# A product-key expert layer: the first key tile's similarities and dense products placed among the mixes, the second tile's similarities ahead of the first turn-over, and the first distances shared between two engines

## What was changed

The norm stage gets a new schedule. Group 0's sums, root and scaling follow the first mix, not the second. The two similarity copies of tile 0 stand behind the squares of mixes 2 and 3. The dense products of tile 0 with their GELUs (eight quarters) are spread over mixes 9 to 13, and the loads of expert_down and expert_up are issued from the first mix on. Groups are now 1, 3, 4, 6 and 2 tiles; in the last two ScalarE scales, with a reciprocal by VectorE. VectorE makes a group's sums at one mix and its scaling at the next. The similarities of tile 1 move from behind the first turn-over to the end of the norm stage. In the keyed stage the first two distance sets are shared: ScalarE makes 9 of 16 and VectorE 7, as before only in the last tile. Twenty-two steps of tile 1's selection run before the first spread, and the quotas of the first three steps go from 30 to 25. The semaphore `norm_ready` is new.

```diff
@@ -250,7 +250,7 @@
 ld_mix0 ld_mix1 ld_mix2 ld_mix3 ld_mix4 ld_mix5 ld_mix6 ld_mix7 mixed
 wgr_ready cond_gate x1_turned smx_ready gate_soft
 xb_turned xbt_copied h1_done h1_relu h2_done h2_relu y1_done ys1_ready bcol1_ready
-wkey_done wkey_copied gates_set half_mixed scaled_n n_turned xn_ready
+wkey_done wkey_copied gates_set half_mixed norm_ready scaled_n n_turned xn_ready
 sims_done sims_copied sims_taken picked parts_ready packs_ready packs_turned turn_copied coded lo_places lo_made hot_ready g_done weighed_hid
 hid_done gelu_done out0_done out1_done out_added ld_store
 """.split()
@@ -1263,13 +1263,20 @@
 
 SIMILAR_AT = (2, 3)
 TURN_AT = 4
-FIRST_QUOTA = (30, 30, 30, 200)
+FIRST_QUOTA = (25, 25, 25, 200)
 NEXT_QUOTA = (20, 20, 3, 200)
 LATER_QUOTA = (0, 0, 0, 0, 20, 20, 20, 20)
-WEIGHTS_AT = (3, 4, 5, 6, 8, 10, 11, 12)
-
-NORMED = (0, 1, 4, 8, 12, 16)
-LAST_ACT = 9
+WEIGHTS_AT = (0, 1, 2, 3, 6, 7, 8, 9)
+
+NORMED = (0, 1, 4, 8, 14, 16)
+BY_DVE = 3
+ROOT0 = 3
+SHARED = 9
+
+
+def by_act(i, k):
+
+    return SHARED if i + 1 == NT or (i == 0 and k < 2) else SUB
 
 
 def norms_pe(e, m, s):
@@ -1285,19 +1292,29 @@
                              m.keyp[:, half * 8 + g, :], start=True, stop=True)
             q.then_inc(s["wkey_done"], 1)
     e.wait_ge(s["ys1_ready"], GT)
-    for i in range(NT):
-        if i == 1:
-            for half in range(2):
-                similar_pe(e, m, s, 0, half)
-        if i == NORMED[-2]:
-            for q in range(NQ):
-                hidden_pe(e, m, s, 0, q)
-        e.wait_ge(s["scaled_n"], i + 1)
-        if i > 1:
-            e.wait_ge(s["xn_ready"], i - 1)
-        for c in range(KD):
-            q = e.transpose(banks[:, 4 + i % 2, c * P:(c + 1) * P], m.att[:, i, c * P:(c + 1) * P], m.ident[:, :])
-        q.then_inc(s["n_turned"], 1)
+
+    def turned(g):
+        for i in range(NORMED[g], NORMED[g + 1]):
+            e.wait_ge(s["scaled_n"], i + 1)
+            if i > 1:
+                e.wait_ge(s["xn_ready"], i - 1)
+            for c in range(KD):
+                q = e.transpose(banks[:, 4 + i % 2, c * P:(c + 1) * P], m.att[:, i, c * P:(c + 1) * P], m.ident[:, :])
+            q.then_inc(s["n_turned"], 1)
+
+    turned(0)
+    for half in range(2):
+        similar_pe(e, m, s, 0, half)
+    turned(1)
+    for q in range(2):
+        hidden_pe(e, m, s, 0, q)
+    turned(2)
+    for q in range(2, NQ):
+        hidden_pe(e, m, s, 0, q)
+    similar_pe(e, m, s, 1, 0)
+    turned(3)
+    similar_pe(e, m, s, 1, 1)
+    turned(4)
 
 
 def norms_act(e, m, s):
@@ -1323,7 +1340,16 @@
             x.then_inc(s["xn_ready"], 1)
 
     def root(g):
-        root_act(e, s, m.rms[:, NORMED[g]:NORMED[g + 1]], 3 + g)
+        root_act(e, s, m.rms[:, NORMED[g]:NORMED[g + 1]], ROOT0 + g)
+
+    def scaled(g):
+        e.wait_ge(s["norm_ready"], g - BY_DVE + 1)
+        for i in range(NORMED[g], NORMED[g + 1]):
+            e.activation(m.att[:, i, :], m.att[:, i, :], ACT.Copy, scale=m.rms[:, i:i + 1]).then_inc(s["scaled_n"], 1)
+
+    def gelus(*quarters):
+        for q in quarters:
+            gelu_act(e, m, s, 0, q)
 
     first_half(0)
     for i in range(NT):
@@ -1333,17 +1359,38 @@
         if i > 1:
             e.wait_ge(s["squared"], 2 * NT + i - 1)
         e.activation(m.ys[i % 2][:, :], m.att[:, i, :], ACT.Square, accum_out=m.ssq[:, i:i + 1]).then_inc(s["squared"], 1)
-        if i in NORMED[1:-1]:
-            g = NORMED.index(i) - 1
-            root(g)
-            turned(g)
-            if g == 0:
-                for half in range(2):
-                    similar_act(e, m, s, 0, half)
-    root(len(NORMED) - 2)
-    for q in range(NQ):
-        gelu_act(e, m, s, 0, q)
-    turned(len(NORMED) - 2)
+        if i == 0:
+            root(0)
+        elif i == 1:
+            turned(0)
+        elif i in (2, 3):
+            similar_act(e, m, s, 0, i - 2)
+        elif i == 4:
+            root(1)
+        elif i == 6:
+            turned(1)
+        elif i == 8:
+            root(2)
+        elif i == 9:
+            gelus(0, 1)
+        elif i == 10:
+            turned(2)
+        elif i == 11:
+            gelus(2, 3)
+        elif i == 12:
+            gelus(4, 5)
+        elif i == 13:
+            gelus(6, 7)
+        elif i == 14:
+            root(3)
+        elif i == 15:
+            scaled(3)
+    root(4)
+    similar_act(e, m, s, 1, 0)
+    turned(3)
+    similar_act(e, m, s, 1, 1)
+    scaled(4)
+    turned(4)
 
 
 def norms_dve(e, m, s, own, selection):
@@ -1360,13 +1407,21 @@
         e.tensor_scalar(m.ident_k, m.ident[:, :], float(PKEYS), None, ALU.mult).then_inc(*own.up())
         e.wait_ge(own.sem, own.n)
 
-    def group(g):
-        span = slice(NORMED[g], NORMED[g + 1])
+    span = lambda g: slice(NORMED[g], NORMED[g + 1])
+
+    def sums(g):
         e.wait_ge(s["squared"], 2 * NT + NORMED[g + 1])
-        scale_sums_dve(e, s, m.rms[:, span], m.ssq[:, span], 1e-5, own)
-        invert_dve(e, s, m.rms[:, span], 3 + g, own)
-        for i in range(NORMED[g], NORMED[g + 1]):
-            e.tensor_scalar(m.att[:, i, :], m.att[:, i, :], m.rms[:, i:i + 1], None, ALU.mult).then_inc(s["scaled_n"], 1)
+        scale_sums_dve(e, s, m.rms[:, span(g)], m.ssq[:, span(g)], 1e-5, own)
+
+    def scales(g):
+        rms = m.rms[:, span(g)]
+        if g < BY_DVE:
+            invert_dve(e, s, rms, ROOT0 + g, own)
+            for i in range(NORMED[g], NORMED[g + 1]):
+                e.tensor_scalar(m.att[:, i, :], m.att[:, i, :], m.rms[:, i:i + 1], None, ALU.mult).then_inc(s["scaled_n"], 1)
+        else:
+            e.wait_ge(s["sqrt_done"], ROOT0 + g)
+            e.reciprocal(rms, rms).then_inc(s["norm_ready"], 1)
 
     edges()
     for i in range(NT):
@@ -1374,11 +1429,18 @@
         mix_landed(e, s, i, 1, 1)
         e.scalar_tensor_tensor(m.att[:, i, :], m.mixb2[(2 * i + 1) % 8], m.gate[:, i, 1:2], m.att[:, i, :], ALU.mult, ALU.add
                                ).then_inc(s["mixed"], 1)
-        if i in NORMED[1:-1]:
-            group(NORMED.index(i) - 1)
-        if i >= 4:
+        if i == 0:
+            sums(0)
+            scales(0)
+        elif i in NORMED[2:-1]:
+            sums(NORMED.index(i) - 1)
+        elif i - 1 in NORMED[2:-1]:
+            scales(NORMED.index(i - 1) - 1)
+        if i >= 3:
             advance(selection, 10)
-    group(len(NORMED) - 2)
+    sums(len(NORMED) - 2)
+    advance(selection, 6)
+    scales(len(NORMED) - 2)
 
 
 def norms_sp(e, m, s, io):
@@ -1635,8 +1697,6 @@
             x.then_inc(s["g_done"], 1)
 
     turn_over(0)
-    for half in range(2):
-        similar_pe(e, m, s, 1, half)
     for i in range(NT):
         for k in range(NS):
             spread(i, k, range(SUB))
@@ -1665,7 +1725,7 @@
             e.wait_ge(s["iotax_ready"], 1)
         if step > 1:
             e.wait_ge(s["lo_made"], step - 1)
-        for t in range(SUB if i + 1 < NT else LAST_ACT):
+        for t in range(by_act(i, k)):
             x = e.activation(m.offs[step % 2][:, t, :], m.iota_lo, ACT.Identity,
                              bias=m.lo_off[i % 2][:, k * SUB + t:k * SUB + t + 1])
         x.then_inc(s["lo_places"], 1)
@@ -1679,8 +1739,6 @@
 
     turn_over(0)
     place(0, 0)
-    for half in range(2):
-        similar_act(e, m, s, 1, half)
     place(0, 1)
     for i in range(NT):
         for k in range(NS):
@@ -1712,7 +1770,7 @@
                         bcast(m.hi_place[i % 2][:, cols], "p (g o t) -> p g o t", [P, SUB // SET, NC, SET], o=1, t=SET),
                         ALU.is_equal).then_inc(*own.up())
         e.wait_ge(s["lo_places"], step + 1)
-        far = SUB if i + 1 < NT else LAST_ACT
+        far = by_act(i, k)
         x = e.tensor_scalar(m.lo[n][:, 0:far], m.offs[n][:, 0:far], 0.0, None, ALU.is_equal)
         for t in range(far, SUB):
             x = e.tensor_scalar(m.lo[n][:, t, :], m.iota_lo, m.lo_off[i % 2][:, k * SUB + t:k * SUB + t + 1], 0.0,
@@ -1737,7 +1795,9 @@
 
     for _ in selections[0]:
         pass
+    advance(selections[1], 14)
     code_dve(e, m, s, own, 0)
+    advance(selections[1], 8)
     for k in range(2):
         spread(0, k)
     for i in range(NT):
```

## The program it belongs to

```python
inv = jax.lax.rsqrt(jnp.mean(x * x, axis=-1, keepdims=True) + EPS)
x_norm = x * inv * norm_w
q = (x_norm @ wq).reshape(B, T, HEADS, 2, DIM_KEY)          # 8 heads, 2 halves, 128
sim = jnp.einsum('bthpd,hkpd->pbthk', q, keys)              # 64 keys for each half
s1, i1 = jax.lax.top_k(sim[0], K)                           # K = 16
s2, i2 = jax.lax.top_k(sim[1], K)
all_idx = (i1[..., :, None] * NUM_KEYS + i2[..., None, :]).reshape(B, T, HEADS, K * K)
all_scores = (s1[..., :, None] + s2[..., None, :]).reshape(B, T, HEADS, K * K)
final_scores, pk = jax.lax.top_k(all_scores, K)
final_idx = jnp.take_along_axis(all_idx, pk, axis=-1)
wd = expert_down[final_idx]                                 # of 4096 experts
wu = expert_up[final_idx]
hidden = jax.nn.gelu(jnp.einsum('btd,bthkd->bthk', x_norm, wd), approximate=False)
hidden = hidden * jax.nn.relu(final_scores)
out = jnp.einsum('bthk,bthkd->btd', hidden, wu)
```

## Where the time went without the edit

| | us |
|---|---|
| median of 3 runs | 1844.03 (1843.78 to 1845.3) |
| the profiled execution, its own time | 1842.99 |
| its span in the trace | 1841.6 |
| granted TensorE clock, mean | 0.915 |

### One profiled run, no edit

The page is one execution under the profiler, slowest core; times in us unless marked ns, Lnnn a source line. Parts: engine busy times, 40 slices in busy tenths (PEclk is TensorE's granted clock), DMA queues, the critical chain, the costliest instruction groups (busy, mean ns, idle before and its releaser), DMA issues.

```text
span 1841.6 us, 44109 instructions
## 1 busy us (share of the span) xinstructions
PE 1587.8 (86%) x15760; PEld 1399.1 (76%) x15760; DVE 1150.8 (62%) x5104; ACT 991.9 (54%) x3427; POOL 206.6 (11%) x247
## 2 busy tenths in 40 slices
PE   6876959999976599999846579999999999999989
PEld 3443649999975599999825478888888888888888
DVE  5996441111114433233245799999999999999985
ACT  4876212332324011111044678878888888888873
POOL 0000011111115111111051000000000000000000
PEclk9997569999995699999977789999999999999999
DMA  7000165555645477777452000000000000000000
GB/s 214 24 2 1 47 225 175 179 204 173 195 143 165 171 252 255 248 250 270 171 189 89 1 2 5 5 2 5 5 5 5 5 5 5 5 5 2 5 5 10
DMA packets 91021, 171.50 MB, mean 93 GB/s; under 512 B 7989, under 2 KB 43701, under 8 KB 90422
## 3 DMA queue, kind: packets, MB, share of 16 engines
q1 hardware_dynamic: 83990, 150.07, 24.1%
q0 software_dynamic: 6816, 18.62, 3.3%
HBM read 152.15 MB, written 16.52 MB: 92 GB/s over the span
## 4 chain that ended last, share of the span: by engine, by line
PE 41%; DVE 34%; ACT 9%; issue 3%; DMA 2%; POOL 1%; DVEq 0%; ACTq 0%; POOLq 0%
PE banks L1143 12%; PE banks L891 8%; PE banks L875 7%; DVE att L1722 5%; DVE hs L1470 4%; ACT tokens L1669 4%; ACT weights L1669 4%; PE banks L1168 4%; DVE att L1716 3%; DVE hs L1465 3%; DVE weights L1731 2%; DVE weights L1511 2%; PE banks L1603 2%; PE banks L641 2%; DVE hs L1457 1%
## 5 line engine op out<-in xcount | busy, mean ns | idle before, releaser
L1603 PE MATMUL banks<-weights 128*128 128x256 f32 x1024 | 254.3, 393 | 12.0 <-DVE weights L1731 12.0
L1577 PEld LDWEIGHTS banks<-weights 128*128 128x128 f32 x2048 | 253.7, 196 | 11.5 <-issue 5.6
L1577 PE MATMUL banks<-weights 128*128 128x128 f32 x2048 | 255.4, 280 | 5.5 <-ACT weights L1588 5.5
L1631 PEld LDWEIGHTS banks<-att 128*128 128x128 bf16 x6144 | 211.8, 102 | 34.5 <-DVE att L1722 22.2
L1631 PE MATMUL banks<-att 128*128 128x32 bf16 x6144 | 217.2, 197 | 10.9 <-DVE att L1722 10.6
L1603 PEld LDWEIGHTS banks<-weights 128*128 128x128 f32 x1024 | 187.8, 193 | 34.7 <-DVE weights L1731 13.7
L1229 ACT ACTIVATE ht<-banks,bcol 128x128 f32<-128x128 f32 x156 | 44.6, 368 | 273.2 <-PE banks L1143 266.8
L943 ACT ACTIVATE ht<-banks,bcol 128x128 f32<-128x128 f32 x312 | 89.1, 369 | 185.6 <-PE banks L891 185.6
L1669 ACT ACTIVATE weights<-iotap,xg 128x128 bf16<-128x128 bf16 x512 | 152.9, 390 | 13.5 <-DVE xg L1553 13.5
L841 POOL DMA_INDIRECT xg<-rows_in,inverse x78 | 74.1, 949 | 716.7 <-DVE inverse L810 277.4
L1669 ACT ACTIVATE weights<-iotap,iotag 128x128 bf16<-128x128 bf16 x484 | 144.7, 391 | 15.3 <-DVE iotag L1553 14.8
(11 more groups left out here) (245 smaller groups left out, 2527.7 us busy)
## 6 DMA issues: line engine op xcount, KB each, us to landing
weights<-in_w1T SPq DMA_DIRECT2D x39, 1024.0 KB, 4.9
weights<-in_W SPq DMA_DIRECT2D x39, 1024.0 KB, 6.4
weights<-in_W SPq DMA_DIRECT2D x47, 512.0 KB, 3.5
rows_out<-ys SPq DMA_DIRECT2D x78, 128.0 KB, 1.7
weights<-in_w2T SPq DMA_DIRECT2D x8, 1024.0 KB, 11.3
weights<-in_downT SPq DMA_DIRECT2D x4, 1024.0 KB, 9.4
weights<-in_up SPq DMA_DIRECT2D x4, 1024.0 KB, 9.4
weights<-in_xT SPq DMA_DIRECT2D x4, 512.0 KB, 4.4
```

What stands on the lines that cost most here:

```text
L1577: x = e.matmul(banks[:, b, h * P:(h + 1) * P], m.downT[:, c, (CQ * q + h) * P:(CQ * q + h + 1) * P], m.xnT[:, c, i * P:(i + 1) * P], start ...
L1603: x = e.matmul(banks[:, B_OUT + i % 2, 0:D], m.hid[:, c, i % 2 * P:(i % 2 + 1) * P], m.up[:, c, :], start=(c == 0), stop=(c == NC - 1))
L1631: x = e.matmul(banks[:, B_G + n, t * NC:(t + 1) * NC], m.lo[n][:, t, :], m.hw[n][:, part].rearrange("p (g c t) -> p g c t", c=NC, t=SET)[: ...
```

## Timing with the edit

Faster: a run takes 1.0% less time than it did.

| | before | changed |
|---|---|---|
| median, us | 1843.9 (1842.56 to 1845.3, 4 runs) | 1825.81 (1821.68 to 1828.06, 4 runs) |
| ratio | | 0.9899, 95% interval 0.988 to 0.9919 |
| span of the profiled execution, us | 1841.6 | 1825.3 |
| granted clock, mean | 0.915 | 0.917 |

The account below looks back on a forecast made before the run. Two chains were taken to bound the start of the keyed stage: VectorE's first selection, then what VectorE waits for. Terms of about 4, 7 and 3 us sum to 14 us, giving 1830 us, between 1823 and 1839.

Parts of the forecast that it names:

- What is saved at the start is kept to the end.: Later tiles of the keyed stage: VectorE, busy 48.4 of 50 us, paces them, so the start's saving stays to the end.
- The dense products are not worth their 13.78 us; about 4 us come of an earlier end of the first selection.: Norm stage: 13.78 us of moved products not booked; first selection ends at about 986 us, not 991, booked as about 4 us.
- A chain of 10 to 12 us stands in their place.: Before the first turn-over: six tiles' turns, half the second similarities, two scalings and two more turns, estimated at 10 to 12 us.
- ScalarE's waits for dense products take something back.: Mixes of the norm stage: ScalarE must wait for three pairs of dense products at clock 0.59, taking back part of the gain.
- the rival of 1850 us: Norm stage: cold dense products and earlier loads end the mixes 20 us later, overtaking the gain, at 1850 us; slower given 0.04.
- The wait for the second similarities and the sharing: about 7 us net.: First two distance sets: VectorE's 4.51 and 7.70 us waits shrink to about 3, less 2 x 1.23 us; about 7 net.
- Twenty-two early steps fill idle time, about 3 us.: Start of the keyed stage: 22 steps of the second selection fill idle time, about 3 us.
- the first term: Norm stage: the earlier end of the first selection, about 4 us.
- the second: First two distance sets: the moved wait for the second similarities and the shared distances, about 7 us net.
- the third: Start of the keyed stage: 22 steps of the second selection in idle time, about 3 us.

## Afterwards

### Why the prediction was right on the time, and where it was off

The forecast was 1830 us, between 1823 and 1839, a gain of 14 us; measured were 1825.81 us against 1843.9, a gain of 18.1 us. The cause of the gain is that VectorE, which sets the pace of the keyed stage, comes to its steady work sooner: its four waits between the end of the first selection and the third set of distances fell from 26.6 us to 11.8, and 3.2 us of the second selection were done in time in which it had stood idle. By runs of each half alone it is two causes of about equal size. The new schedule of the norm stage alone, which moves the dense products of the first tile into the mixes, took 1836.82 us, where the kernel before, timed beside it, took 1843.55; its trace gains 9.0 us up to the second turn-over. The new start of the keyed stage alone (second similarities ahead of the turn-over, shared distances, 22 early steps of the selection) took 1835.33 us and gains 8.1. Together they gain 18.4 us up to that mark in the trace.

Step by step (lengths are counted from the norm stage's begin, the first product of TensorE in it):

- **What is saved at the start is kept to the end.** It held. VectorE is busy 48.34 of 50 us in the steady part, and the time from the second turn-over to the end was 777.5 to 780.1 us in eight traces.
- **The dense products are not worth their 13.78 us; about 4 us come of an earlier end of the first selection.** The size held: the first turn-over came 4.85 us sooner. By the trace the two parts held too: the selection ended 4.6 us sooner (61.8 us after the begin, in the kernel before 66.4), and from its end to the turn-over it took 9.27 us where it had taken 9.52. What the sum does not say is the condition. Before, the turn-over waited for the dense products, which ran until 998.8 us, while the selection had ended at 991.3. With the dense products put back behind the mixes of the changed kernel the selection ended earlier than in any other, at 57.0 us, and the kernel still took 1837.14 us, 11.3 more than the changed one: VectorE stood idle for 22.88 us until they were done. So the dense products had to leave for the earlier selection to count. The new norm stage alone, with the second similarities still behind the turn-over, brings it 10.0 us forward. Ahead of the turn-over the second similarities lengthen the chain behind the selection by 3.6 us (9.27 against 5.65), and by 3.5 with the old norm stage.
- **A chain of 10 to 12 us stands in their place.** Nearly: from the end of the selection to the turn-over it was 9.27 us. It begins so late because VectorE makes the last group's sums behind the selection's big steps. With these sums and the reciprocal moved among the big steps the length fell to 4.06 us and the kernel took 1818.65 us.
- **ScalarE's waits for dense products take something back.** It held, at 3 to 6 us. Without the dense products among the mixes the selection ended 57.0 us after the begin, with them at 60.3 to 64.8 us in five traces; in three of the five, the changed kernel among them, 1.8 us of the difference come of a lower granted clock in the first tile's similarities, ahead of any dense product. The fear behind the rival of 1850 us, that cold products and earlier loads would make the mixes end 20 us later, did not come true: the last mix ended 53.4 us after the begin, in the kernel before 55.9. In the mixes 96 of the products took 10.88 us, against 13.78 behind them in the kernel before. TensorE was busy there 21.21 of 33 us, not 11.27, and its granted clock was 0.84, not 0.59; that the one brings the other no run here isolates. In three of the other traces with this norm stage the products took 12.2 to 12.5 us.
- **The wait for the second similarities and the sharing: about 7 us net.** Measured 8.0 us from the first turn-over to the first weighing, 19.46 to 11.44. VectorE's two waits of 4.51 and 7.70 us, forecast to shrink to 3 in all, fell to 1.05, and to 2.47 with the early steps of the selection taken out. Undoing the sharing alone lengthens this stretch by 3.1 us and cost 1.0 us in the medians, which the intervals do not tell apart; the rest, 4.9 us, goes with the removed wait, which was not tried by itself.
- **Twenty-two early steps fill idle time, about 3 us.** This term was too small. From the first weighing to the second turn-over the time fell from 43.35 to 37.81 us, by 5.5. The work moved ahead was 3.2 us, as forecast; the other 2.3 us are waits of VectorE. About 1.0 of them belongs to the sharing: the wait for the third set of distances fell from 2.18 to 1.19 us, and was 2.18 again with the sharing undone. The other 1.3 us go with the early steps and run over ScalarE: in the kernel before it stood idle for 10.20 us ahead of copying the third tile's similarities, until VectorE had taken the second tile's out of the same buffer, and VectorE then waited 2.19 us for its distances; now the waits are 5.58 and 0.85 us. With the early steps alone taken out again they were 8.78 and 2.21 us, and the stretch 42.36 us.

The lines of ScalarE and VectorE that show this, of the kernel before and of the changed one:

```profile
1044.47 0.59 ACT L1440 COPY ht<-banks 128x512 f32<-128x512 f32 x1 [10.20 <-DVE hs L1489]
...
1049.76 0.69 DVE L1716 TENSOR_SCALAR att<-tokens 128x2048 bf16<-128x2048 bf16 x1 [2.19 <-ACT tokens L1669]
```

```profile
1028.26 0.58 ACT L1502 COPY ht<-banks 128x512 f32<-128x512 f32 x1 [5.58 <-DVE hs L1551]
...
1033.56 0.69 DVE L1774 TENSOR_SCALAR att<-tokens 128x2048 bf16<-128x2048 bf16 x1 [0.85 <-ACT tokens L1729]
```

The gain is 4 us above the forecast: 0.85 us in the first term, 1 in the second and 2.5 in the third.

On the price of function tables: the Trainium skill (ScalarE: Activation LUTs, section Table sets: the hidden batching unit) advises to do all calls of one set before those of another. The changed schedule goes the other way: from the norm stage on it loads four tables (root, GELU, root, GELU; 1.28 us each in the timeline) where the kernel before loaded two, and is 18.1 us faster. With the dense products put back behind the mixes it loads two again and takes 11.3 us more, for the two more loads let the dense products leave the chain. The one that VectorE saw, ahead of the second-last root, is part of a wait of 1.43 us.

### What to carry to other kernels

When an engine that sets the pace idles at the head of a stage, find what ended last and move that first: here an earlier end of the selection was worth nothing while 13.78 us of products stood behind it, and once they were gone the next link (sums queued behind five big steps) showed. Work that is moved ahead of a mark still costs there (3.5 us for the second similarities), so count by marks on both sides, and price a head start by the waits that it dissolves as well as by the work that it moves. Compare lengths from a mark, not times: the begin of the stage wandered by 5 us between traces. And look inside a length before it is put down to an edit: two traces of one program can differ in it by a gather or by the granted clock.

### What the runs showed of the hardware

The begin of the norm stage lay between 920.55 and 925.76 us in eight traces, though all that runs before it is the same in all of them. That is as much as some of the parts that were measured here, and a median of a few runs can carry it along: without the sharing the trace is 2.3 us slower from the norm stage's begin on, and yet its profiled span is 1822.4 us, below the changed kernel's 1825.3.

From that begin on, too, the same work differed from trace to trace. Four products of the first tile's similarities took 1.98 us at a granted clock of 1.00 and 3.78 us at 0.50 (2.4 and 1.2 GHz), four traces each; the four products just ahead of them ran at 0.50 in seven traces and at 0.55 in the kernel before, and no run here shows why the clock had risen by then in some of the traces only. The 96 dense products in the mixes took 10.88 us in two traces and 12.20 to 12.51 us in three. In the changed kernel TensorE had stood idle for 3.09 us ahead of the turns that come just before them, and ran them at 1.00; with the early steps taken out a gather landed later, TensorE had stood idle for 4.61 us, and the clock over the first six us was 0.72. These two, 1.7 and 1.3 us, are why one and the same norm stage took 71.1 us to the first turn-over in the one trace and 74.1 in the other. In a third trace of it, without the sharing, the near agreement at 71.0 us is a balance: the similarities were 1.8 us faster and the dense products 1.6 us slower.
